# Split side weights kept in DRAM and fetched job by job into a ring of three SBUF slots

## The diff under test

`wt` now holds W_lin only. The left and right parts go through `wr`, three slots of 6 KB a partition; job k uses slot k % 3. When a side block has been split (steps V), SP stores the slot to a DRAM tensor, 128 rows of 6 KB in one piece. In all other groups ScalarE issues, right behind its copy of the result of job k, the load for job k + 3 (or, from k = 9 on, for job k - 9 of the next group). TensorE waits for that load before the job. In the two phases where blocks are split, step V of job k + 3 stands behind job k and waits for the store of slot k % 3; at the change of layer three side blocks instead of seven are made in the H phase ahead, and nine instead of five in the M phase.

```diff
-    late = {k: [sides[k + 7]] for k in range(5)}
-    for i in range(6):
-        late[i + 5] = third(f"t{i} w{i}" if i < 5 else "t5 h5 d5")
-    change = iteration_steps(True, False, sides[:7], late)
+    late = {k: [sides[k + RING]] for k in range(K_SIDES - RING)}
+    for i, k in enumerate((1, 3, 5, 7, 9, 10)):
+        late[k] = late.get(k, []) + third(f"t{i} w{i}" if i < 5 else "t5 h5 d5")
+    change = iteration_steps(True, False, sides[:RING], late)
...
+    sides_split = nc.dram_tensor("sides_split_dram", (L, K_SIDES, P, 2 * KC * P), F32, kind="Internal").ap()
...
-        wt = sb("wt", [P, 3, 2, KC, H], F32R)
+        wt = sb("wt", [P, 2, KC, H], F32R)
+        wr = sb("wr", [P, RING, 2, KC, P], F32R)
...
+        def side_job(step):
+            return 2 * step[2] + step[1]
+
+        def ring_count(layer, N, k):
+
+            return 16 * (K_SIDES // RING * (N - 1 - layer) + k // RING + 1)
...
                         sp.wait_ge(v_split if kind == "V" else w_turned, kind_count(first, block_of(step)))
+                        if kind == "V":
+                            k = side_job(step)
+                            sp.dma_start(sides_split[i // W_JOBS, k], wr[:, k % RING].rearrange("p a c n -> p (a c n)").bitcast(F32)
+                                         ).then_inc(v_stored[k % RING], 16)
                         if next_block(i):
                             load_weights(next_block(i))
...
-                        last = nc.tensor.matmul(pm[:, k % M_BANKS, t0 * P:t1 * P], wt[:, lr, a, kc, oc * P:(oc + 1) * P],
+                        last = nc.tensor.matmul(pm[:, k % M_BANKS, t0 * P:t1 * P], wr[:, k % RING, a, kc, :],
...
                             if fresh:
                                 pe.wait_ge(v_split, kind_count(first, ("V", k % 2, k // 2)))
+                            else:
+                                pe.wait_ge(ring_loaded[k % RING], ring_count(next_layer, N, k))
...
-                        _, mat, ob = step
-                        nc.scalar.copy(wt[:, mat, HI, :, ob * P:(ob + 1) * P],
+                        k = side_job(step)
+                        if k >= RING:
+                            act.wait_ge(v_stored[k % RING], 16 * (K_SIDES // RING * (i // W_JOBS) + k // RING))
+                        nc.scalar.copy(wr[:, k % RING, HI],
                                        stage.rearrange("p (c n) -> p c n", c=KC)).then_inc(v_hi, 1)
...
                         nc.scalar.copy(gt_part(k, HI), by_node(pm[:, k % M_BANKS, :])).then_inc(m_hi, 1)
+
+                        after = k + RING
+                        if after < K_SIDES and first not in (-1, PER - 1) or (
+                                after >= K_SIDES and first not in (PER - 2, GROUPS - 2)):
+                            next_layer = 1 if first + 1 >= PER else 0
+                            if first in (-1, PER - 1):
+                                act.wait_ge(v_stored[k % RING], 16 * K_SIDES // RING * (next_layer + 1))
+                            act.dma_start(wr[:, k % RING].rearrange("p a c n -> p (a c n)").bitcast(F32),
+                                          sides_split[next_layer, after % K_SIDES]).then_inc(ring_loaded[k % RING], 16)
```

More of the change, by code:

```diff
@@ L52 @@
 K_SIDES = 12
+RING = 3
 H_SLOTS = (0, 1, 2, 0)
@@ L79, in iteration_steps @@
 def iteration_steps(has_next, norm, weights_h=(), weights_m={}):
-    v = [[step] for step in weights_h] + [[]] * 7
+    v = [[step] for step in weights_h] + [[]] * (7 - len(weights_h))
     if not has_next:
@@ L238, in gnn_kernel @@
         v_split = sem("v_split")
+        v_stored = [sem(f"v_stored{i}") for i in range(RING)]
+        ring_loaded = [sem(f"ring_loaded{i}") for i in range(RING)]
         unit_ready = sem("unit_ready")
@@ L610, in walk @@
                         i = w_index(first, step)
-                        _, mat, ob = step
-                        at = slice(ob * P, (ob + 1) * P)
+                        slot = wr[:, side_job(step) % RING]
                         pool.wait_ge(v_hi, kind_count(first, step))
-                        nc.gpsimd.tensor_tensor(wt[:, mat, LO, :, at], w_stage(i)[1].rearrange("p (c n) -> p c n", c=KC),
-                                                wt[:, mat, HI, :, at].bitcast(F32), ALU.subtract).then_inc(v_split, 1)
+                        nc.gpsimd.tensor_tensor(slot[:, LO], w_stage(i)[1].rearrange("p (c n) -> p c n", c=KC),
+                                                slot[:, HI].bitcast(F32), ALU.subtract).then_inc(v_split, 1)
                     if kind == "W":
@@ L619, in walk @@
                         pool.wait_ge(w_hi, kind_count(first, step))
-                        nc.gpsimd.tensor_tensor(wt[:, mat, LO, :, at], turned[:].rearrange("p (c n) -> p c n", c=KC),
-                                                wt[:, mat, HI, :, at].bitcast(F32), ALU.subtract).then_inc(w_split, 1)
+                        nc.gpsimd.tensor_tensor(wt[:, LO, :, at], turned[:].rearrange("p (c n) -> p c n", c=KC),
+                                                wt[:, HI, :, at].bitcast(F32), ALU.subtract).then_inc(w_split, 1)
                     if kind == "X":
@@ L640, in project @@
             def project(k, t0, t1, rest_split=None):
-                oc, lr = k // 2, k % 2
                 for kc in range(KC):
@@ L719, in walk @@
                                     pm[:, j % M_BANKS, 0:HALF], ht[:, kc, t, a, :],
-                                    wt[:, LIN, b, kc, half * HALF:(half + 1) * HALF],
+                                    wt[:, b, kc, half * HALF:(half + 1) * HALF],
                                     start=(n == 0), stop=(n == 3 * KC - 1))
@@ L794, in walk @@
                         act.wait_ge(w_turned, kind_count(first, block_of(step)))
-                        nc.scalar.copy(wt[:, mat, HI, :, ob * P:(ob + 1) * P],
+                        nc.scalar.copy(wt[:, HI, :, ob * P:(ob + 1) * P],
                                        turned[:].rearrange("p (c n) -> p c n", c=KC)).then_inc(w_hi, 1)
@@ L899, in walk @@
                         at = slice(ob * P, (ob + 1) * P)
-                        low_part(wt[:, mat, LO, :, at], turned[:].rearrange("p (c n) -> p c n", c=KC),
-                                 wt[:, mat, HI, :, at]).then_inc(w_split, 1)
+                        low_part(wt[:, LO, :, at], turned[:].rearrange("p (c n) -> p c n", c=KC),
+                                 wt[:, HI, :, at]).then_inc(w_split, 1)
                     elif kind == "M" and step[3] == TILES:
```

## The program it belongs to

```python
h = jnp.maximum(_layernorm(x, axis=-1), 0.0)
for l in range(2):
    m_left = jnp.einsum('bsh,oh->bso', h, W_left[l])
    m_right = jnp.einsum('bsh,oh->bso', h, W_right[l])
    u_left = jnp.einsum('bih,bjh->bij', h, m_left) / sqrt(768)
    u_right = jnp.einsum('bih,bjh->bij', h, m_right) / sqrt(768)
    u = u_left * adj_tri + u_left * diag_mask + u_right * jnp.swapaxes(adj_tri, 1, 2)
    e = jnp.exp(u) * adj
    attention = e / (jnp.sum(e, axis=2, keepdims=True) + 1e-10)
    h_lin = jnp.einsum('bsh,oh->bso', h, W_lin[l]) + b_lin[l]
    h = relu(layer_norm(attention @ h_lin, ln_a[l], ln_b[l]))
out = x + h
```

## Where the time went without the edit

| what | value |
|---|---|
| device time, median of 3 runs | 2732.27 us (2730.7 to 2732.67) |
| span of the profiled execution | 2728.6 us |
| PE busy | 2701.4 us (99%) |
| DVE busy | 1639.2 us (60%) |
| ACT busy | 714.8 us (26%) |
| POOL busy | 174.9 us (6%) |
| mean granted TensorE clock | 0.998 |
| DMA moved | 204.80 MB, mean 75 GB/s |
| queue q1 (issued by SP), share of the 16 DMA engines | 29.5% |
| queue q10 (issued by ACT) | 1.0% |

### Profiler output for the unedited kernel

How to read it: one execution, slowest core, us unless ns; L and a number is a source line. 1 busy time by engine, 2 the same in 40 slices (tenths; PEclk the granted TensorE clock), 3 DMA queues, 4 the chain that set the end, 5 groups by cost and what they waited for, 6 DMA issues and landing times.

```text
span 2728.6 us, 40229 instructions
## 1 busy us (share of the span) xinstructions
PE 2701.4 (99%) x13900; PEld 2424.5 (89%) x13900; DVE 1639.2 (60%) x3386; ACT 714.8 (26%) x1178; POOL 174.9 (6%) x244
## 2 busy tenths in 40 slices
PE   8999999999999999999999999999999999999997
PEld 7999889998889998899888999889998899998897
DVE  5665566665566655666566565556565566555656
ACT  4233222333223232223331222112222122221222
POOL 5000000000000000000130000000000000000000
PEclk9999999999999999999999999999999999999999
DMA  7233322333223333234352222122221222222211
GB/s 191 66 84 93 88 77 70 80 85 94 79 70 82 78 96 86 64 77 101 72 126 70 52 63 63 52 69 52 63 63 56 67 57 56 63 65 62 64 46 60
DMA packets 561351, 204.80 MB, mean 75 GB/s; under 512 B 501664, under 2 KB 520096, under 8 KB 561312
## 3 DMA queue, kind: packets, MB, share of 16 engines
q1 hardware_dynamic: 543904, 200.09, 29.5%
q10 hardware_dynamic: 17408, 4.20, 1.0%
HBM read 123.99 MB, written 76.02 MB: 73 GB/s over the span
## 4 chain that ended last, share of the span: by engine, by line
PE 96%; DVE 2%; SPq 1%; ACT 1%; DMA 0%; issue 0%; POOL 0%; DVEq 0%; POOLq 0%
PE pm L647 56%; PE pm L718 29%; PE pu L706 7%; PE pc L741 4%; PE pu L741 1%; SPq L414 0%; DMA side<-in_x_dram 0%; DVE ht L860 0%; DVE xstats L1026 0%; DVE side L1013 0%; POOL wt L614 0%; DMA side<-in_L_gnn_W_right_dram 0%; POOL wt L620 0%; DVE turned L895 0%; DVE side L1003 0%
## 5 line engine op out<-in xcount | busy, mean ns | idle before, releaser
L647 PE MATMUL pm<-ht,wt 128*128 128x512 f32 (+1 forms) x6930 | 1605.0, 389 | 6.6 <-DVE ht L860 4.6
L647 PEld LDWEIGHTS pm<-ht,wt 128*128 128x128 f32 x6930 | 1288.7, 188 | 267.2 <-issue 3.6
L718 PE MATMUL pm<-wt,ht 128*128 128x384 f32 x4608 | 815.6, 334 | 1.5 <-DVE wt L860 1.5
L718 PEld LDWEIGHTS pm<-wt,ht 128*128 128x128 f32 x4608 | 797.3, 188 | 1.7 <-issue 1.7
L860 DVE TENSOR_TENSOR gt<-pm,gt 128x512 fp32r<-128x512 f32 x384 | 265.4, 691 | 697.7 <-ACT gt L807 694.8
L807 ACT CAST gt<-pm 128x512 fp32r<-128x512 f32 x384 | 224.8, 585 | 1092.7 <-PE pm L647 1091.9
L860 DVE TENSOR_TENSOR hl<-pm,hl 128x384 fp32r<-128x384 f32 x256 | 141.2, 552 | 187.8 <-ACT hl L812 186.2
L812 ACT CAST hl<-pm 128x384 fp32r<-128x384 f32 x256 | 122.9, 480 | 429.9 <-PE pm L718 429.8
L706 PEld LDWEIGHTS pu<-gt,ht 128*128 128x128 f32 x1536 | 210.8, 195 | 9.6
L706 PE MATMUL pu<-gt,ht 128*128 128x256 f32 x1536 | 214.3, 282 | 0.0
L607 POOL TENSOR_TENSOR col<-col,powers 128x1 f32<-128x1 f32 x128 | 71.8, 561 | 1944.5 <-DVE col L994 1890.2
(11 more groups left out here) (93 smaller groups left out, 958.4 us busy)
## 6 DMA issues: line engine op xcount, KB each, us to landing
side<-in_x_dram SPq DMA_DIRECT2D x126, 384.0 KB, 3.4
h_dram<-side SPq DMA_DIRECT2D x124, 384.0 KB, 2.4
rows<-h_dram SPq DMA_DIRECT2D x496, 96.0 KB, 3.0
out_dram<-side SPq DMA_DIRECT2D x62, 384.0 KB, 2.5
mask<-in_adj_dram SPq DMA_DIRECT2D x32, 128.0 KB, 2.5
ebd<-us ACTq DMA_DIRECT2D x64, 64.0 KB, 2.1
side<-in_L_gnn_W_right_dram SPq DMA_DIRECT2D x10, 384.0 KB, 4.3
side<-in_L_gnn_W_left_dram SPq DMA_DIRECT2D x8, 384.0 KB, 3.6
```

The lines of the kernel that those rows point to most:

```text
L647: last = nc.tensor.matmul(pm[:, k % M_BANKS, t0 * P:t1 * P], wt[:, lr, a, kc, oc * P:(oc + 1) * P], ht[:, kc, t0:t1, b, :], start=(kc == 0 ...
L718: last = nc.tensor.matmul(pm[:, j % M_BANKS, 0:HALF], ht[:, kc, t, a, :], wt[:, LIN, b, kc, half * HALF:(half + 1) * HALF], start=(n == 0) ...
```

## Forecast, written ahead of the run

The prediction took TensorE, busy for 99% of the span, to bound the kernel; it added losses in the steady groups, at the start and at the change of layer: 2732 + 5 + 8 + 7 = 2752 us, range 2735 to 2790.

## On the chip

New time over old: 1.0214, so slower.

The changed kernel takes 2790.24 us (median of 4 runs, 2784.56 to 2797.35) against 2731.82 us (4 runs): a ratio of 1.0214, 95% interval 1.0198 to 1.023. It is slower by 58 us. The profiled execution spans 2789.0 us.

What follows compares the result with a forecast made beforehand.

Steps and rivals of the forecast that it cites:

- Direction: Whole kernel: slower, 2752 us; chances: slower 0.76, within 0.2% 0.21, faster 0.03.
- a ring load fits into two jobs: Steady groups: a load lands in 4.5 us, 6 to 7 beside other traffic, and just fits into two jobs, 8.35 us.
- Nothing for the extra wait on TensorE: Steady groups: TensorE's added wait for each ring load was given no cost in the sum.
- 5 us lost in the steady groups, where ScalarE's copy is late: Steady groups: 0.1 to 0.2 us lost per group where ScalarE's copy is late, about 5 us in 31 groups.
- 8 us at the start: Start, where weights are split: twelve stores, 26 us of full queues, push a share of 0.82 past 1; 8 us lost.
- 7 us at the change of layer: Change of layer: stores, three blocks ahead instead of seven, two staging slots with each load behind a store; 7 us lost.

## Afterwards

### Why the prediction was wrong

**The measured outcome and its cause.** The kernel became 2.1% slower, 2731.8 to 2790.2 us, because the added DMA traffic and the new order of the weight steps delay transfers for which VectorE waits in its own order; while it waits it does not free PSUM banks, and TensorE, with two banks for these results, stops. Most of TensorE's added idle time ends with VectorE freeing a bank; one wait of 5.4 us at the change of layer ends with the last W_lin block itself. No matmul waited for a ring load. The parts, each from a run of its own: with the bytes of every ring load halved the steady groups of layer 0 lost 0.0 us instead of 14.9, and the kernel took 2769.3 us; with all split blocks kept in SBUF and only the stores added the start lost 15.2 of its 18.7 us (2750.4 us); with all kept and only the new order, the change of layer lost 13.7 of its 26.8 us (2745.6 us), and with order and stores 24.2 (2767.0 us). The phase losses are each read from one profiled execution.

**Direction: right.** The forecast was slower, 2752 us, from three terms of 5, 8 and 7 us. The measured terms are 14.9, 18.7 and 26.8 us, two to four times as large, and the measured time, 2790.24 us, lies at the very edge of the range of 2735 to 2790.

**Step "a ring load fits into two jobs": right.** The estimate was 4.5 us to landing alone and 6 to 7 beside other traffic, against 8.35 us for two jobs. Measured: 5.1 us in the median, and no wait of TensorE for it. The share of busy queues was forecast at 0.7 and came to 0.66 in layer 0 and 0.59 in layer 1. Nothing for the extra wait on TensorE was right too: in layer 1, where each job has that wait, a group took 84.08 us as before.

**Step "5 us lost in the steady groups, where ScalarE's copy is late": the term was too small and its reason wrong.** ScalarE was not the cause: with the bytes of each ring load halved, and all of ScalarE's copies, issues and waits left in, the loss was gone. VectorE's wait for the turned rows of `h`, which it did not have in layer 0 before, became 71.3 us in all and up to 7.5 us at once. In one such wait of 7.5 us a 96 KB load took 10.78 us to land (at most 3.8 us at the same place before), the queues being busy to 0.97 around it. Only what exceeds the slack of two PSUM banks reaches TensorE: with waits of up to 3.0 us (half the bytes) nothing was lost. Nor is the loss spread over 31 groups. Layer 1 loses nothing although its DMA share went from 0.25 to 0.59. VectorE shows no wait for those rows there. The program differs in two ways: the rows are asked for an M phase earlier, and no new `h` is made from `x` in the M phase, so less traffic runs beside the ring (no more than 0.75 in any 14 us of one group). No run tells the two apart. For the steady groups the prediction looked at the deadline of the new transfers alone and not at those of the old ones beside them.

The Trainium skill, "DMA: Bandwidth & Descriptors", section "Issuing engines are not separate DMA queues", says that transfers started by different engines run on the same 16 DMA engines and interleave. This case agrees: the ring's loads come from ScalarE's queue, and the `x` loads on SP's went from 3.4 to 5.7 us to landing, and to 4.3 with the ring's bytes halved.

**Step "8 us at the start": right in mechanism, mis-sized.** Full queues were foreseen, and the share from 30 to 60 us is 1.00 (0.82 before). The term measured 18.7 us. The stores alone gave 15.2 us of it, with a longest wait of TensorE of 7.2 us. The largest stall hangs on one load in VectorE's order. The last `x` tile of the next group landed 8.9 us after its issue (5.3 before), kept VectorE waiting 9.08 us (5.46 before), and TensorE idle for 11.53 us (1.65 before), as the timeline of the changed kernel shows:

```profile
73.26 0.39 ACTq L834 DMA_DIRECT2D wr<-sides_split_dram  x1
73.38 0.42 SPq L469 DMA_DIRECT2D side<-in_x_dram  x1
73.84 8.17 SPq L427 DMA_DIRECT2D rows<-h_dram  x4
...
82.30 1.02 DVE L1054 BATCH_NORM_STATS2 xstats<-side 128x6 f32<-128x384 f32 x2 [9.08 <-DMA side<-in_x_dram]
...
84.42 6.54 PE L662 MATMUL pm<-ht,wr 128*128 128x512 f32 x18 [11.53 <-DVE gt L888]
```

**Step "7 us at the change of layer": right in the list of causes, mis-sized most of all, 26.8 us.** The prediction named three blocks ahead instead of seven, two staging slots, and loads behind stores, and priced them together by queue share. The runs price them: order alone 13.7 us (about 9 of it the blocks ahead, 5 the placing of W_lin), stores 10.5 us on top of it, the ring and its first loads the last 2.6. Putting each store behind the next raw block's load gave 12 us of the kernel's time back. What the pricing by share missed is that half of the loss needs no added byte: a turned W_lin load takes 4.9 to 5.5 us from its issue to VectorE even with no store or ring load (about 6 and more in the changed kernel), and in the new order it is issued so late that VectorE stands still for it.

**The clock, not in the sum at all.** Where TensorE had stood idle at the start and at the change of layer, it often came back at a lower clock. The windows of the changed kernel around two single jobs, just before and just after the 11.53 us of idle time at the start:

```profile
68.60:72.90 4.30, 4.29 (x20) 3.22 (x18) 0.66 (x1) 0.00 (x0) 1.42 (x1) 1.00 0.91 142
84.40:91.00 6.60, 6.58 (x20) 5.27 (x21) 1.58 (x3) 2.24 (x4) 1.84 (x1) 0.65 0.92 283
```

The same 18 matmuls took 4.27 us at a granted clock of 1.00 and 6.54 us where the mean was 0.65, part at 2.4 and part at 1.2 GHz. At the change of layer four such stretches lasted 10.02, 6.01, 10.54 and 8.64 us where the same work takes 8.35, 4.27, 8.35 and 6.41 at the full clock: 7.8 of the 26.8 us. At the start the job after the long wait and one before it (5.85 instead of 4.27 us) give 3.9 of the 18.7. About 1.1 us more of the start's loss lies in a lowered stretch at 13 to 17 us, ahead of the first store (17.05 us), behind a wait of 2.03 us: 18 matmuls took 3.68 us there, and 2.38 before behind a wait as long (2.04). Half of the eight traces have it and half do not, so it may be chance and not a cost of the change; no run settles that. In layer 0 no wait, the longest 2.73 us, was followed by a lowered clock (1.00 from 106 to 1383 us), while one of 1.83 us at the change of layer was. The Trainium skill, "TensorE: Matmul & The Clock Gate", section "What's actually happening", has the array's clock at one of two levels, 1.2 or 2.4 GHz, by how busy it has been. The trace agrees: the lowered stretches of 10.02, 6.01, 10.54, 8.64 and 6.54 us each stand behind an idle time (3.99, 1.83, 7.67, 5.41 and 11.53 us).

### What to carry to other kernels

When a change adds traffic, list every transfer that some engine waits for in its own order, and price the delay of those, not only the deadline of the new one; an engine that frees buffers passes a late transfer on to TensorE as soon as it exceeds what the banks allow. Put bulk stores behind the next latency-bound load of the same queue (12 us here), and try asking a phase earlier for rows that are turned (not tried here; layer 1, which does it, lost nothing). Price a moment by the queue share of that moment and not by the mean. Where work moves inside a tuned phase, count how long before its use each load is issued, and add a lower clock behind the idle stretches of TensorE (11.7 us at the start and the change of layer here).

### What the runs showed that was not expected

- Layer 1 ran 1258 us at a mean DMA share of 0.59 and 171 GB/s without losing a tenth of a us; layer 0 at 0.66 lost 15 to 20 us.
- The loss in layer 0 falls on different groups in different executions: groups 3, 4 and 5 lost 2.4, 1.5 and 1.4 us in the changed kernel's trace, and with each store behind the next load group 3 lost nothing and groups 5 and 6 lost 4.2 and 4.0. The runs of the changed kernel spread over 13 us, those of the kernel before over 2.
- Twelve stores of 768 KB cost 15.2 us at the start and 5.5 us at the change of layer in the same kernel, the one with all split blocks kept in SBUF and the old order.
